# Two-pass attention and a bfloat16 cache of some experts in DRAM, in a kernel of two expert layers around one attention layer

**Profile.** The page is one execution under the profiler, slowest core; times in us unless marked ns, Lnnn a source line. Parts: engine busy times, 40 slices in busy tenths (PEclk is TensorE's granted clock), DMA queues, the critical chain, the costliest instruction groups (busy, mean ns, idle before and its releaser), DMA issues.

```text
span 2846.5 us, 31191 instructions; the slowest of 8 cores (2759.4 to 2846.5 us)
## 1 busy us (share of the span) xinstructions
PE 1853.5 (65%) x9930; PEld 896.2 (31%) x9930; DVE 967.9 (34%) x1757; ACT 521.0 (18%) x834; POOL 791.2 (28%) x798
## 2 busy tenths in 40 slices
PE   0578865898999897513333478967767777768700
PEld 0333332443444343201222233323333333334300
DVE  1584311221222121286345775311211112112156
ACT  0501111221222121122112500111111212112200
POOL 2000132454555454100000000034444444445300
PEclk9989976777778777655555589988988999889855
DMA  9105289998889989877100103299898899895688
GB/s 215 53 1 88 42 173 180 206 191 179 179 181 191 186 177 183 199 264 195 28 1 12 49 1 60 41 167 189 173 189 172 179 196 187 165 179 127 148 282 315
DMA packets 128365, 422.79 MB, mean 149 GB/s; under 512 B 60867, under 2 KB 60995, under 8 KB 110290
## 3 DMA queue, kind: packets, MB, share of 16 engines
q0 software_dynamic: 102288, 328.51, 58.9%
q1 hardware_dynamic: 25922, 92.28, 9.3%
HBM read 1361.18 MB, written 117.44 MB: 519 GB/s over the span
## 4 chain that ended last, share of the span: by engine, by line
PE 37%; DMA 33%; DVE 16%; issue 7%; another core or an unknown queue 2%; ACT 2%; POOL 2%; DVEq 1%; SPq 0%; ACTq 0%; POOLq 0%
DMA xln<-xln_d,rowi 19%; DMA xg<-xln_d,rowi 9%; PE pgu L342 7%; PE pd L317 7%; PE pgu L333 7%; DVE x_sb L774 4%; DMA wT<-pout_d 4%; PE pd L279 4%; PE pgu L263 3%; PE pgu L253 2%; PE pt L294 2%; DMA xln_d<-xln 1%; PE px L303 1%; DVE bnscr L466 1%
## 5 line engine op out<-in xcount | busy, mean ns | idle before, releaser
L991 POOL DMA_INDIRECT wT<-wch,idxwi x288 | 287.9, 1000 | 592.2 <-PE pt L294 219.4
L983 POOL DMA_INDIRECT xln<-xln_d,rowi x128 | 129.7, 1013 | 845.2 <-issue 444.0
L317 PE MATMUL pd<-wT,hfm 128*128 128x512 bf16 x1152 | 334.4, 443 | 13.1 <-DVE hfm L747 10.7
L333 PE MATMUL pgu<-wT,xgT 128*128 128x512 bf16 x1152 | 311.1, 419 | 37.5 <-DVE xgT L739 31.4
L747 DVE COPY hfm<-px 128x512 bf16<-128x512 bf16 x192 | 81.5, 424 | 725.2 <-PE px L303 453.9
L342 PE MATMUL pgu<-wT,xgT 128*128 128x512 bf16 x1152 | 300.3, 408 | 0.0
L760 DVE TENSOR_TENSOR sG<-pgu,sG 128x512 bf16<-128x512 f32 x192 | 132.7, 691 | 326.3 <-PE pgu L342 290.8
L739 DVE COPY xgT<-pt 128x1024 bf16<-128x1024 bf16 x192 | 131.2, 683 | 306.6 <-PE pt L294 294.2
L294 PE MATMUL pt<-ident,xln 128*128 128x128 bf16 x1024 | 90.1, 240 | 214.8 <-DMA xln<-xln_d,rowi 208.8
L900 ACT COPY spool<-pd 128x512 f32<-128x512 f32 x192 | 112.1, 586 | 526.6 <-PE pd L317 512.5
L900 ACT COPY xfm<-pd 128x512 f32<-128x512 f32 x192 | 112.1, 586 | 508.0 <-PE pd L317 475.6
(11 more groups left out here) (174 smaller groups left out, 2033.1 us busy)
## 6 DMA issues: line engine op xcount, KB each, us to landing
wT<-pout_d SPq DMA_DIRECT2D x32, 2048.0 KB, 9.6
wT<-wsh POOLq DMA_DIRECT2D x4, 3072.0 KB, 32.9
x_sb<-x SPq DMA_DIRECT2D x4, 2048.0 KB, 23.8
xln_d<-xln SPq DMA_DIRECT2D x32, 256.0 KB, 2.1
y<-x_sb SPq DMA_DIRECT2D x16, 512.0 KB, 11.0
wT<-wch,idxwi POOLq DMA_INDIRECT x288
xln<-xln_d,rowi POOLq DMA_INDIRECT x128
xfm<-wch,idxwi POOLq DMA_INDIRECT x96
```

The costliest lines, as they stand in the source:

```text
L317: i_ = te.matmul(pD[h2][:, 0:512], hT[k % 2][:, 128 * c:128 * (c + 1)], wL[b][:, o:o + 512], start=(c == 0), stop=(c == IC - 1))
L333: i_ = te.matmul(pGU[k % 2][:, 0:512], xT[:, 128 * kk:128 * (kk + 1)], wL[b][:, 512 * kk:512 * (kk + 1)], start=(kk == 0), stop=(kk == KC ...
L991: g.indirect_dma_start(out=wL[b][:, WCOL[part][0]:WCOL[part][1]], out_offset=None, in_=wch[part], in_offset=IndirectOffsetOnAxis(idxwi[:, ...
```

**Timings so far.**

| what | value |
|---|---|
| median of 3 runs | 2846.12 us |
| the profiled execution's own time | 2848.11 us |
| its span (slowest core, core 3) | 2846.5 us |
| TensorE busy | 1853.5 us (65%) |
| VectorE busy | 967.9 us (34%) |
| software DMA queue (gathers, scatters, weights) | 328.51 MB, 58.9% of 16 engines' span |
| granted clock, mean of core 3 | 0.789 |
| start of the routing matmuls, first and second layer | 103.18 and 1612.46 us |
| first chain entry on a token gather, first and second layer | 344.30 and 1852.48 us |
| first chain entry on a merge load, first and second layer | 1183.30 and 2708.28 us |

**Reference program.**

```python
x = x + 0.5 * ffn(layernorm(x))
x = x + attn(layernorm(x))
x = x + 0.5 * ffn(layernorm(x))

def attn(x):                      # one head of 128
    q, k, v = x @ wq, x @ wk, x @ wv
    s = (q @ k.T) / sqrt(128)     # causal mask, then a softmax over k
    return softmax(mask(s)) @ v @ wo

def ffn(x):                       # 32 experts of 1024 -> 512 -> 1024, float32 weights
    scores = sigmoid(x @ router_weight.T)
    # 2 of 4 groups by the sum of their two best, then the 4 best experts in them
    w = scores[top4] / sum(scores[top4]) * 2.5
    mixed = sum(w[e] * ((silu(x @ gate[e].T) * (x @ up[e].T)) @ down[e].T) for e in top4)
    return mixed + (silu(x @ sgate.T) * (x @ sup.T)) @ sdown.T   # shared, 1024 wide
```

**Change tried.** Attention goes over the scores twice: a first pass takes the maximum of each query row, in wide matmuls over whole rows; a second computes the scores transposed (keys on partitions), adds the negative maximum by a matmul, and sums the probabilities by a matmul with ones, so that nothing is transposed. The q, k and v projections run between the tiles of LayerNorm 1. For the experts, GpSimd issues DRAM-to-DRAM copies with a cast: 7 experts at the start, 13 more after the first layer's merge and the second load of the shared weights. Where an expert changes, one gather of 12288 columns reads the cache, and a second one, issued after the first has landed, reads the float32 table; for each row one of the two is out of bounds. Both are issued when the down matmuls that used the buffer are done.

```diff
+NCACHE = (7, 20)
...
+    wcache = nc.dram_tensor("wcache", [NCACHE[1] * 128, 12288], BF16, kind="Internal").ap()
...
+    def pe_proj(te, nt):
+        te.wait_ge(S["ln_cp"], TT + 4 * (nt + 1))
         te.wait_ge(S["s_w"], 64)
         for w, wb_ in enumerate((wqb, wkb)):
-            for nt in range(NNT):
-                te.wait_ge(S["at_pc"], NNT * w + nt)
-                for kk in range(KC):
-                    i_ = te.matmul(pGU[w][:, 0:NTW], wb_[:, 128 * kk:128 * (kk + 1)],
-                                   xfm[:, T * kk + NTW * nt:T * kk + NTW * (nt + 1)],
-                                   start=(kk == 0), stop=(kk == KC - 1))
-                i_.then_inc(S["at_pj"], 1)
-        for tg in range(4):
-            te.wait_ge(S["at_pc"], 8 + tg)
-            for ts_ in range(4):
-                tt_ = 4 * tg + ts_
-                for kk in range(KC):
-                    i_ = te.matmul(pGU[2][:, 128 * ts_:128 * (ts_ + 1)],
-                                   xfm[:, T * kk + 128 * tt_:T * kk + 128 * (tt_ + 1)],
-                                   wvb[:, 128 * kk:128 * (kk + 1)],
-                                   start=(kk == 0), stop=(kk == KC - 1))
+            if nt >= 1:
+                te.wait_ge(S["at_pc"], 3 * nt + w - 2)
+            for kk in range(KC):
+                i_ = te.matmul(pGU[w][:, 0:NTW], wb_[:, 128 * kk:128 * (kk + 1)],
+                               xfm[:, T * kk + NTW * nt:T * kk + NTW * (nt + 1)],
+                               start=(kk == 0), stop=(kk == KC - 1))
             i_.then_inc(S["at_pj"], 1)
+        if nt >= 1:
+            te.wait_ge(S["at_pc"], 3 * nt)
+        for ts_ in range(4):
+            t = 4 * nt + ts_
+            for kk in range(KC):
+                i_ = te.matmul(pGU[2][:, 128 * ts_:128 * (ts_ + 1)],
+                               xfm[:, T * kk + 128 * t:T * kk + 128 * (t + 1)],
+                               wvb[:, 128 * kk:128 * (kk + 1)],
+                               start=(kk == 0), stop=(kk == KC - 1))
+        i_.then_inc(S["at_pj"], 1)
+
+    def pe_at_max(te):
         te.wait_ge(S["at_pc"], 12)
         for qi in range(TT):
-            pe_at_scores(te, qi)
-            if qi >= 1:
-                pe_at_ctx(te, qi - 1)
-        pe_at_ctx(te, TT - 1)
+            ps = pS[qi % 2]
+            if qi >= 2:
+                te.wait_ge(S["at_m"], qi - 1)
+            for b in range(qi // 4 + 1):
+                w = min(512, 128 * (qi + 1) - 512 * b)
+                te.matmul(ps[:, 512 * b:512 * b + w], qfm[:, 128 * qi:128 * (qi + 1)],
+                          kfm[:, 512 * b:512 * b + w], start=True, stop=(b < qi // 4))
+            te.matmul(ps[:, 128 * qi:128 * (qi + 1)], ident[:, :], maskq[:, :],
+                      start=False, stop=True).then_inc(S["at_mx"], 1)
+        te.wait_ge(S["at_hl"], 1)
+        te.transpose(pT[0:32, 0:128], hilo, ident[:, :]).then_inc(S["at_mt"], 1)
+        te.wait_ge(S["at_mr"], 1)
+
+    def pe_at_score(te, n):
+        G, j = ATB[n]
+        n0 = max(0, 128 * (j - 4 * G))
+        ps = pGU[n % 4][:, n0:512]
+        if n >= 4:
+            te.wait_ge(S["at_e"], n - 3)
+        te.matmul(ps, kfm[:, 128 * j:128 * (j + 1)], qfm[:, 512 * G + n0:512 * (G + 1)],
+                  start=True, stop=False)
+        i_ = te.matmul(ps, ones128[0:32, :], mshift[:, 512 * G + n0:512 * (G + 1)],
+                       start=False, stop=(j < 4 * G))
+        if j >= 4 * G:
+            i_ = te.matmul(pGU[n % 4][:, n0:n0 + 128], ident[:, :], maskk[:, :],
+                           start=False, stop=True)
+        i_.then_inc(S["at_s"], 1)
+
+    def pe_at_ctx(te, n):
+        G, j = ATB[n]
+        n0 = max(0, 128 * (j - 4 * G))
+        te.wait_ge(S["at_e"], n + 1)
+        if j == 0 and G >= 2:
+            te.wait_ge(S["at_n"], G - 1)
+        te.matmul(pCtx[G % 2][:, n0:512], vtm[:, 128 * j:128 * (j + 1)],
+                  atr[n % 8][:, n0:512], start=(j == 0), stop=(j == 4 * G + 3))
+        te.matmul(pSum[G % 2][:, n0:512], ones128[:, :], atr[n % 8][:, n0:512],
+                  start=(j == 0), stop=(j == 4 * G + 3)).then_inc(S["at_c"], 1)
+
+    def pe_attention(te):
+        pe_at_max(te)
+        for n in range(len(ATB) + 2):
+            if n < len(ATB):
+                pe_at_score(te, n)
+            if n >= 2:
+                pe_at_ctx(te, n - 2)
+        te.wait_ge(S["at_n"], 4)
+
...
                     pe_ln_tile(te, 1, t)
+                    if t % 4 == 1 and t > 4:
+                        pe_proj(te, t // 4 - 1)
+                pe_proj(te, 3)
                 pe_attention(te)
...
-        dv(v.scalar_tensor_tensor(out=idxwi[:, :], in0=schede, scalar=65536.0, in1=schedf,
-                                  op0=ALU.mult, op1=ALU.add))
+        k = dv(v.scalar_tensor_tensor(out=schede, in0=schede, scalar=65536.0, in1=schedf,
+                                      op0=ALU.mult, op1=ALU.add))
+        v.wait_ge(dv.sem, k)
+        k = dv(v.tensor_scalar(out=schedf, in0=schedf, scalar1=128.0 * NCACHE[inv],
+                               scalar2=65536.0, op0=ALU.is_lt, op1=ALU.mult))
+        dv(v.tensor_copy(out=idxci[:, :], in_=schede))
+        v.wait_ge(dv.sem, k)
+        dv(v.tensor_tensor(out=idxwi[:, :], in0=schede, in1=schedf, op=ALU.add))
...
     def dve_attention(v, dv):
...
+            v.wait_ge(S["at_mx"], qi + 1)
+            v.tensor_reduce(out=mxn[:, qi:qi + 1], in_=pS[qi % 2][:, 0:128 * (qi + 1)],
+                            axis=AX.X, op=ALU.max, negate=True).then_inc(S["at_m"], 1)
+        v.wait_ge(S["at_m"], TT)
+        k = dv(v.tensor_copy(out=hilo[:, 0:TT], in_=mxn[:, :]))
+        v.wait_ge(dv.sem, k)
+        k = dv(v.tensor_tensor(out=mlo[:, :], in0=mxn[:, :], in1=hilo[:, 0:TT],
+                               op=ALU.subtract))
+        dv(v.tensor_tensor(out=diag2, in0=ident[0:32, 0:TT], in1=ident[0:32, TT:2 * TT],
+                           op=ALU.add))
+        v.wait_ge(dv.sem, k)
+        v.tensor_copy(out=hilo[:, TT:2 * TT], in_=mlo[:, :]).then_inc(S["at_hl"], 1)
+        v.wait_ge(S["at_mt"], 1)
+        k = dv(v.tensor_copy(out=mT, in_=pT[0:32, 0:128]))
+        v.wait_ge(dv.sem, k)
+        v.tensor_tensor(out=mshift.rearrange("p (t q) -> p t q", t=TT),
+                        in0=mT.unsqueeze(1).broadcast_to([32, TT, 128]),
+                        in1=diag2.unsqueeze(2).broadcast_to([32, TT, 128]),
+                        op=ALU.mult).then_inc(S["at_mr"], 1)
+        for G in range(4):
+            v.wait_ge(S["at_c"], ATC[G])
+            if G >= 1:
+                v.wait_ge(S["at_n"], G)
+            k = dv(v.reciprocal(out=rsc[:, :], in_=pSum[G % 2]))
+            v.wait_ge(dv.sem, k)
+            v.tensor_tensor(out=ctxfm[:, 512 * G:512 * (G + 1)], in0=pCtx[G % 2],
+                            in1=rsc[:, :], op=ALU.mult).then_inc(S["at_n"], 1)
+
...
     def act_attention(s):
...
+        for n, (G, j) in enumerate(ATB):
+            n0 = max(0, 128 * (j - 4 * G))
+            s.wait_ge(S["at_s"], n + 1)
+            if n >= 8:
+                s.wait_ge(S["at_c"], n - 7)
+            s.activation(out=atr[n % 8][:, n0:512], in_=pGU[n % 4][:, n0:512],
+                         func=AF.Exp, scale=SCALE_ATT).then_inc(S["at_e"], 1)
...
-        g.wait_ge(S["s_x1"], 16)
+        g.wait_ge(S["s_x3"], 16)
         for a in range(2):
             g.dma_start(out=wT_sb[2 * a][:, :], in_=wsh_in[a]).then_inc(S[f"w_sh{a}"], 16)
...
+    def pool_convert(g, lo, hi):
+        for e in range(lo, hi):
+            g.dma_start(out=wcache[128 * e:128 * (e + 1), :],
+                        in_=wall_in[128 * e:128 * (e + 1), :]).then_inc(S["w_cv"], 16)
+
+    def pool_sp_c(g, k, bound, inv):
         b = k % NL
         j = PL * b + k // NL
         g.indirect_dma_start(
-            out=wL[b][:, WCOL[part][0]:WCOL[part][1]], out_offset=None, in_=wch[part],
+            out=wL[b], out_offset=None, in_=wcache[0:128 * NCACHE[inv], :],
+            in_offset=IndirectOffsetOnAxis(idxci[:, j:j + 1], 0),
+            bounds_check=bound["ca"], oob_is_err=False).then_inc(S[f"sp_wc{b}"], 16)
+
+    def pool_sp_w(g, k, bound, inv):
+        b = k % NL
+        j = PL * b + k // NL
+        g.wait_ge(S[f"sp_wc{b}"], 16 * (PL * inv + k // NL + 1))
+        g.indirect_dma_start(
+            out=wL[b], out_offset=None, in_=wall_in,
             in_offset=IndirectOffsetOnAxis(idxwi[:, j:j + 1], 0),
-            bounds_check=bound["wc"],
-            oob_is_err=False).then_inc(S[f"sp_w{'gd'[part]}{b}"], 16)
+            bounds_check=bound["wc"], oob_is_err=False).then_inc(S[f"sp_wg{b}"], 16)
 
     def pool_sp_out(g, inv, k, bound):
         j = PL * (k % NL) + k // NL
 
     def pool_sparse(g, inv, bound):
         g.wait_ge(S["rt_row"], inv + 1)
+        bound["ca"] = bound["ca%d" % inv]
         for p in range(2):
             g.wait_ge(S[f"ln_st{p}"], 16 * (TT // 2) * (inv + 1))
         for k in range(XB):
             pool_sp_x(g, inv, k, bound)
```

(144 more changed lines are left out.)

**Outcome.** Change in run time: +27.5%.

The changed kernel took 3625.49 us (median of 4 runs, 3611.99 to 3671.07) against 2842.16 us before (now the median of 4 runs): a ratio of 1.275, 95% interval 1.2699 to 1.2801. The span of its profiled execution is 3669.5 us on the slowest core, core 5; before it was 2846.5 us on core 3. The profiled execution (3671.07 us) is the slowest of the four, though no core has a low granted clock in it (0.786 to 0.792): its cores 4 to 7 took 3545 to 3670 us and its cores 0 to 3 only 3494 to 3547.

The account below looks back on a forecast made before the run. DMA was taken to bound the sparse stages, a chain of small steps the second attention stretch. Terms -130 - 35 - 100 + 90 + 80 = -95 us gave 2755 us, 8 times in 10 between 2620 and 2910.

Parts of the forecast that it names:

- The two-pass attention alone: Second attention stretch, 1335 to 1600 us, a chain of small steps: claimed to remove about 100 of 265 us.
- Seven copies: First LayerNorm: copies at 20 us each, 140 us, run beside its xln stores with two buffers; claimed about +90 us.
- thirteen copies: Third LayerNorm: 260 us of copies from about 1370 us on, claimed to give back some 80 us of attention's gain.
- about 20 hits: Second sparse stage: cached experts save 200 us of DMA, TensorE then sets the pace near 690 to 720 us; -130 us.
- 7 hits: First sparse stage: cached experts save 70 us, half taken back because both gathers start one block later; -35 us.
- DMA's 92 to 97%: Sparse stages, about 840 us each: DMA engines' busy share, claimed to hold the stages while TensorE has idle time.
- The forecast's rival: Whole kernel: 30 us copies cost LayerNorms 190 and 150 us, sparse stages return 165; about 3020 us; slower by over 2%: 0.17.

**Why the prediction was wrong.**

The forecast was 2755 us, a gain of about 90; the kernel took 3625.49 us against 2842.16. The main cause is twofold. First, the DRAM-to-DRAM copies stand beside the LayerNorms' stores and hold them for as long as the copies last: with the copies issued only after those stores, and nothing else changed, the first LayerNorm ended at 106.0 us instead of 299.0, the stretch with the third took 297.0 us instead of 568.1, 464 us together; the kernel took 3295.77 us, although the second sparse stage then had to wait for the last copies. Second, the new weight loads start later, must land whole, and wait for each other: with the old loads from the table alone, and no copies, the two expert layers took 2194.8 us together instead of 2661.7, 467 us less, and the kernel 2743.78 us. These figures are those of the slowest core of each profiled execution. Core by core the first part is 446 to 468 us and the second 294 to 502, so that they are of about one size, but which is larger stays open.

**"The two-pass attention alone removes about 100 us."** Right, a little low. The stretch from the first merge to the second routing took 297 us once the copies were out of its way, 429.2 before: 132 us, of which the attention itself, 213 us before and 106 after, is 107. With the old loads put back and no cache, the kernel was 4.1% faster than before.

**"Seven copies, 7 x 20 us = 140 us: about +90 us; thirteen copies give back some 80 us."** Right in mechanism, wrong in size: 193 and 271 us. A copy took 28.4 us, not the 20 of a load into the core's own memory; and the LayerNorms beside copies did not lose a part of their time but lasted as long as they did, since most stores of 256 KB took 32 to 37 us in the chain against about 4 without company, and two buffers allow no running ahead. The last of the 13 copies landed 402.5 us after its issue at about 1846 us, near 2249; the second routing began at 2268.9. The Trainium skill, page "DMA: Bandwidth & Descriptors", section "Queues, rings and completion order", says that each DMA engine takes turns between its queues, one packet from each. The trace agrees: a store on the other queue is not held until the copies end, but advances at about the pace of one copy per store (ScalarE waited six times, 26 to 37 us each, in the 227.5 us that the seven copies took to land).

**"In the second sparse stage about 20 hits save 200 us: -130 us; in the first 7 hits: -35 us."** This is the step that failed. The two expert layers did not shrink but grew, by 322 us (the first) and 164 us (the second). I took DMA's 92 to 97% as the bound and counted the bytes saved by hits, which are reads of a cached expert; the later start of the loads and the wait for the cache gather I priced at 35 us in the first stage and at nothing in the second. In fact DMA's work was no longer what set the pace once it could not start early: its busy share fell to 0.52 and 0.49 in windows inside the two sparse stages. The price of the schedule, measured without hits and without copies in the way, was 120 us for starting gate and up a block later (2743.78 to 2863.78 us), 248 us for loading all columns in one gather behind the scatter of a block's outputs (to 3111.65; some 263 by the ratios to the kernel before), and 268 us for an empty gather and a wait in front of each load (to 3379.33): 636 us in the kernel's time. A block takes 5.85 us. With the one late gather, a load followed in the trace was issued 8.6 us before TensorE needed it and took about 26 us to land.

**The hits did save time, less than I wrote.** Between the variant whose cache gathers are all empty and kernels with hits, the first expert layer fell from 1421.2 to 1363.9 us with 7 experts cached (copies issued after the stores), and the second from 1370.2 to 1259.9 with 20 (the changed kernel): 57 and 110 us, where I had 70 and 200 of DMA time. Core by core it is 28 to 62 and 104 to 182 us, so the hits were no large error beside the price of the schedule. That the rest is lost while GpSimd waits and issues is likely, but no run shows it.

**The forecast's rival: slower, at 3020 us, if a copy costs 30 us.** Its price of a copy was right (28.4 us), and nearly so its 190 us for the first LayerNorm (193) and its 150 us for the third, which ended 139 us later than before (568.1 - 429.2, the attention's gain counted in). It failed where it still let the sparse stages return 165 us.

No run removes only the wait between the two gathers of a kernel with hits; what the wait costs was taken from the pair without hits instead. The Trainium skill, page "DMA: Bandwidth & Descriptors", section "Two DMAs through the same engine are not ordered", says that only waiting for the first one's semaphore orders two DMAs. No run here shows that. For each row only one of the two gathers moves anything, so they never write the same bytes; but TensorE waits for the second one alone, and without GpSimd's wait would have to wait for both. That kernel is untested.

**What to carry to other kernels.**

Before counting saved bytes on a busy DMA, work out how long before its use each load is issued, in blocks of compute, and set that against one load's length: here a start one block later cost 120 us and one whole late gather 248 more, while reading cached experts at half the bytes returned 57 and 110. A wait on the queue that issues every transfer is priced at the whole backlog ahead of it, even if the transfer waited for is empty. A bulk copy put into an "idle" stretch can set the pace of every small store there that the next step waits for; look at one such store beside a load in the trace, and charge the full length of the copies.

**What was not expected of the hardware.**

- A cast copy from DRAM to DRAM of 128 rows of 12288 columns took 28.4 us alone on the queue, and 7 of them, issued within 3.1 us, landed about 28.9 us apart ((198.8 + 3.1 - 28.4) / 6); one such load into the core's memory stands in the chain with about 20 us.
- An indirect gather with every row out of bounds is not free behind other transfers: one landed about 20 us after its issue, 1.6 us after the load ahead of it; other entries of the same chain on such empty gathers are 3 to 4 us long.
- With the table alone in one late gather, the eight gate matmuls after a stop of 17.57 us took 3.57 us instead of 1.89; the granted clock was 1.00 (2.4 GHz) before the stop and 0.50 (1.2 GHz) in 10 us of it. The same follows most of TensorE's 64 waits for such loads there and adds to the wait itself.
- The line on DRAM reads in the page of the profile counts rows that move nothing. It gives 1367.47 MB for the table alone and 1971.45 MB with the empty gathers added, 603.98 MB more, which is 192 gathers of 128 rows of 24,576 bytes; the DMA line has 425.76 and 425.90 MB for the two. It is no measure of traffic for gathers of this kind.
